# Next wave's score products in TensorE's last three slots, and the second head's tiles taken from wide to narrow

**Trace summary.** How to read it: one execution, slowest core, us unless ns; L and a number is a source line. 1 busy time by engine, 2 the same in 40 slices (tenths; PEclk the granted TensorE clock), 3 DMA queues, 4 the chain that set the end, 5 groups by cost and what they waited for, 6 DMA issues and landing times.

```text
span 4338.9 us, 75651 instructions
## 1 busy us (share of the span) xinstructions
PE 3356.3 (77%) x20024; PEld 1488.1 (34%) x20241; DVE 2766.7 (64%) x6637; ACT 2114.4 (49%) x4642; POOL 1897.1 (44%) x4116
## 2 busy tenths in 40 slices
PE   6878999998765567676676777767677778899998
PEld 3433333333332223233332333333233333334443
DVE  4656666663365878778787787878778783860001
ACT  0103444444114878677776777777777751000000
POOL 7777777777873434343443434343343420000000
PEclk8778999999876678678776777777777777999999
DMA  3234232221232000000000000000000003010003
GB/s 84 64 71 69 52 60 52 49 50 48 72 83 64 9 20 17 15 19 12 21 11 20 11 20 17 15 19 12 20 11 20 12 5 107 29 42 0 0 0 87
DMA packets 296046, 150.70 MB, mean 35 GB/s; under 512 B 235072, under 2 KB 256576, under 8 KB 295520
## 3 DMA queue, kind: packets, MB, share of 16 engines
q1 hardware_dynamic: 288352, 122.91, 13.2%
q0 software_dynamic: 7168, 22.03, 1.8%
HBM read 102.12 MB, written 41.94 MB: 33 GB/s over the span
## 4 chain that ended last, share of the span: by engine, by line
issue 29%; POOLq 16%; PE 15%; POOL 6%; DVE 6%; DVEq 2%; DMA 1%; SPq 1%; ACT 0%; ACTq 0%
POOLq L852 7%; PE banks L1613 5%; PE banks L1624 4%; PE banks L1535 2%; PE banks L267 2%; POOL pmove L839 2%; POOLq L840 1%; POOL pgap L848 1%; POOLq L847 1%; POOLq L845 1%; DVE w_down L1666 1%; DVE down_above L1660 1%; POOLq L856 1%; POOL pflag L836 1%; POOLq L854 1%
## 5 line engine op out<-in xcount | busy, mean ns | idle before, releaser
L779 ACT ACTIVATE junk<-S,probe 128x256 bf16<-128x256 f32 (+6 forms) x1568 | 1277.8, 821 | 119.8 <-POOLq L893 85.9
L652 PE MATMUL banks<-K,Q 128*128 128x512 bf16 (+3 forms) x1348 | 506.4, 420 | 471.6 <-DVE y L943 240.3
L919 DVE TENSOR_SCALAR_CACHE_REDUCE S<-banks 128x640 f32<-128x640 f32 (+7 forms) x512 | 381.9, 753 | 147.4 <-PE banks L655 147.1
L898 POOL TENSOR_TENSOR probe<-excess,cnt 128x7 f32<-128x7 f32 x192 | 39.1, 203 | 958.5 <-ACT junk L779 957.6
L1363 ACT ACTIVATE gPT<-banks 128x1024 f32<-128x1024 f32 x320 | 299.4, 936 | 301.8 <-PE banks L1281 190.7
L788 ACT ACTIVATE PT<-banks 128x512 f32<-128x512 f32 (+1 forms) x640 | 347.6, 543 | 194.4 <-PE banks L703 185.0
L1613 PE MATMUL banks<-ffn_x,w_gu 128*128 128x512 f32 x896 | 397.4, 603 | 45.0 <-DVE h L1679 32.8
L943 DVE TENSOR_SCALAR_CACHE_REDUCE y<-S,probe 128x256 bf16<-128x256 f32 (+6 forms) x448 | 393.7, 879 | 48.5 <-issue 2.7
L719 PE MATMUL banks<-PT,V 128*32 128x128 f32 x4608 | 317.9, 322 | 94.1 <-ACT PT L788 68.8
L951 DVE MAX8 top<-banks 128x8 f32<-128x256 f32 (+6 forms) x448 | 371.6, 830 | 27.5 <-issue 16.9
L652 PEld LDWEIGHTS banks<-K,Q 128*128 128x128 bf16 x1472 | 154.3, 115 | 665.7 <-DVE y L943 267.5
(11 more groups left out here) (219 smaller groups left out, 5948.1 us busy)
## 6 DMA issues: line engine op xcount, KB each, us to landing
gQ<-qkT SPq DMA_DIRECT2D x128, 128.0 KB, 4.1
Q<-qkT SPq DMA_DIRECT2D x256, 64.0 KB, 2.1
qkT<-parts SPq DMA_DIRECT2D x96, 160.0 KB, 2.4
o<-attended SPq DMA_DIRECT2D x32, 256.0 KB, 3.1
K<-qkT SPq DMA_DIRECT2D x256, 32.0 KB, 2.0
gate_up_weights<-dq_res POOLq DMA_DIRECT2D x32, 224.0 KB, 2.4
w_gu<-gate_up_weights SPq DMA_DIRECT2D x14, 512.0 KB, 7.9
xin<-in_x SPq DMA_DIRECT2D x16, 256.0 KB, 2.8
```

Source lines behind the costliest of these rows:

```text
L652: mm = nc.tensor.matmul(ps[:, lo:hi], b["Q", k][:, r, j * P:(j + 1) * P], b["K", k][:, lo:hi], start=True, stop=not (diagonal or lacking i ...
L779: nc.scalar.activation(b["junk", (m + k) % 2][:, 0:width(j)], b["S", k % 2][:, r, x:x + width(j)], ACT.Sign, bias=b["probe", k % 2][:, r, ...
L919: dve.tensor_scalar(b["S", k % 2][:, r, x:x + width(j)], score_ps(n)[:, 0:width(j)], 1.0, None, ALU.mult, ALU.max, accum_out=b["max", k % ...
```

**Starting point.**

| | before |
|---|---|
| median of 3 runs | 4334.63 us (4329.17 to 4338.93) |
| profiled execution | 4340.44 us, span 4338.9 us |
| granted TensorE clock, mean | 0.826 |
| busy, whole span: PE / DVE / ACT / POOL | 77% / 64% / 49% / 44% |

**Reference program.**

```python
qi, ki = jnp.arange(Sq), jnp.arange(Sq)
causal_future = qi[:, None] < ki[None, :]
draft = jnp.einsum('bhqd,bhkd->bhqk', qr, kr) + jnp.where(causal_future, neg, 0.0)
_, draft_indices = jax.lax.top_k(draft, num_remain)              # num_remain = 128
mask = mask.at[b_idx, h_idx, s_idx, draft_indices].set(0.0)
mask = jnp.where(causal_future, neg, mask)
scores = jnp.einsum('bhqd,bhkd->bhqk', qr, kr) / np.sqrt(HD) + mask
out = jnp.einsum('bhqk,bhkd->bhqd', jax.nn.softmax(scores, axis=-1), v)
```

**Change tried.** The order of the 14 tested tiles changes for the second head, from j = 1 ... 7 to j = 7 ... 1, in ScalarE's signed counts and in VectorE's window, with TensorE's products for it. The wait at the start of a head's seven counts is put at the first in order instead of at j = 1. The score tiles 8 and 9 move from the last slot into the one before it, and tiles 12 to 15 from the first two slots of the next turn into the last slot.

```diff
-        TESTED = [(r, j) for r in range(2) for j in range(1, NB)]
+        TESTED = [(0, j) for j in range(1, NB)] + [(1, j) for j in reversed(range(1, NB))]
...
-        STORES_AT = {NSTEP - 3: range(0, 4), NSTEP - 2: range(4, 8), NSTEP - 1: range(8, 12)}
-        LATE_STORES_AT = {0: range(12, 14), 1: range(14, NTILE)}
+        STORES_AT = {NSTEP - 3: range(0, 4), NSTEP - 2: range(4, 10), NSTEP - 1: range(10, NTILE)}
...
-                    if before and following and i in LATE_STORES_AT:
-                        for n in LATE_STORES_AT[i]:
-                            stored_scores(n, w + 1, (k + 1) % PAIR_BUFFERS, store_tile(w - 1))
...
-                if j == 1:
+                if m % (NB - 1) == 0:
```

**Effect.** The kernel now needs 1.5% less time.

The changed kernel takes 4263.81 us (median of 4 runs, 4260.56 to 4273.03), against 4331.9 us of the kernel before that ran beside it: a ratio of 0.9846, 95% interval 0.9823 to 0.9869, 68 us less.

The account below looks back on a forecast made before the run. The prediction took VectorE to set the pace. It summed 82 us from the late tiles, less 5 for tiles 8 and 10 and 39 for the order, to 38 us less: 4297 us, range 4250 to 4340.

Parts of the forecast that it names:

- Where the gain comes from: VectorE's stores: about 82 us of waiting for TensorE's score products belong to late tiles 12 and 14; the change removes it.
- Why those tiles were late: Next turn's first two slots: tiles 12 and 14 wait 1.26 and 3.12 us behind value products needing ScalarE's exponentials.
- Tiles 8 and 10: VectorE's stores: 10 us saved at tile 8, against a wait of 0.5 us at wider tile 10, 15 us in all.
- The price of the order: Second head, wide tiles first: first store tile up to 2 us later, felt in some turns; 1.3 us a turn, 39 us.
- wide tiles in VectorE's window: Second head's window: wide tiles come first, so TensorE reaches its middle slots later; part of the 39 us.
- wide counts ahead of ScalarE's last exponentials: ScalarE's wide counts, 1142 ns against 500 ns, fall just ahead of the last exponentials before the stores; within the 39 us.
- ScalarE's slack: Next turn's value products start 5 to 7 us later; ScalarE's wait, 9.1 us at the longest, should take that up.

**Why the prediction was right, and where it was off.**

It forecast 38 us less and the change brought 68. The main cause of the gain is the one it named, the wait for the score tiles 12 to 15; two of its other terms were too pessimistic, and one reason was misread. The turns run in a loop of four, passed seven times, and that matters below.

- *Where the gain comes from.* It said that VectorE sets the pace and loses 82 us to the score tiles 12 to 15, which TensorE made only in the next turn's first slots. That is the main cause of the measured time. The waits at tiles 12 and 14 added up to 85.6 us (54.2 + 31.4) and are 0 after the change, and a kernel in which only these four tiles were moved into the last slot gained 90 us of 4344, ratio 0.9792 (0.9772 to 0.9812). The 82 us came out right because they were what is left of the whole wait of 137.3 us; the one turn that it read, with 1.26 and 3.12 us at these tiles, was not typical and would have given 131 us over 30 turns.
- *Why those tiles were late.* It said that they stood behind value products that need ScalarE's exponentials. This step is half wrong. It holds for the third of the loop's four turns, where TensorE waited 2.92 us for an exponential and tile 14 with it (20.9 us over seven passes), and less for the first (8.6 us). The largest waits, 5.2 to 5.9 us at tile 12 in the fourth turn, came from TensorE's jump at the end of its loop: in one of them it stood 3.68 and 1.31 us with no engine to wait for, just ahead of the tile; the fourth turn of the last pass, with no jump behind it, had 0.70 us. With only TensorE's loop written out, the kernel before took 37 us less (0.9907, 0.9882 to 0.9932), and that turn fell from 73.6 to 67.8 us. The moved tiles are made ahead of the jump; the gap is still there after the change (2.81 and 2.36 us), where it costs VectorE little: its idle time ahead of the next reciprocals, which wait for TensorE, is 2.2 us in that turn and 1.7 to 1.9 us in the other three. The Trainium skill, page "Runtime: NRT & Kernel Launch", section "Instruction fetch mechanics", states that a taken branch to a target outside the two pages at hand forces a fetch of that page before the engine goes on; the trace agrees, as the gap of 3.68 us with the jump has a packet of the instruction queue q8 in it, and with the loop written out there is neither gap nor packet.
- *Tiles 8 and 10.* It expected the wait to move from tile 8 (10 us saved) to the wider tile 10 (15 us lost). Tile 8's 8.8 us went, and tile 10 waits 0.2 us in all: a term of 15 us that did not come. In the turns of the loop TensorE was through with the slot's value and score products before VectorE came for tile 10: in one of them its products for that tile began at 2268.11 us and VectorE took it at 2269.11 us without a wait.
- *The price of the order.* It put 39 us, 1.3 us in every turn, on taking the second head from wide to narrow, for wide tiles in VectorE's window that TensorE and ScalarE would come behind, and for wide counts ahead of ScalarE's last exponentials. The mechanism came in part, the size did not: this is the term that was most mis-sized. The exponential that TensorE needs before it makes tile 0, that of its slot 17, does start 1.2 to 2.0 us later after VectorE's choice in every turn of the loop (3.9 us before, 5.1 to 6.0 now). But VectorE feels it mostly in the third turn, where tile 0 waits 1.0 to 1.6 us, 10.1 us in all; the other three turns have a gap of VectorE's own ahead of the first mask of some 3.6 us, against 1.34 us in the third, and no wait at tile 0. On one chip the changed kernel took 4263.89 us and the same kernel with the window in the old order 4247.56 us: a price of 16 us. Of its two named reasons only one is borne out, TensorE's and ScalarE's wait for the window's wide tiles. The wide counts ahead of the last exponentials cost nothing that shows: with the counts alone in the new order the ratio was 0.9785, as with the old order throughout, 0.9784, and slot 17's exponential started 3.9 us after the choice in both. The window alone in the new order was not run, so it stays open whether its price needs the counts beside it.
- *ScalarE's slack.* It said that value products starting later in the next turn would be taken up by ScalarE's wait. They started 6 to 7 us later, as it said (5 to 7), and it did take them up: ScalarE's wait for the value products fell from 283.3 to 89.9 us, that for the score products rose from 157.2 to 306.4 us, and in the turns VectorE waits 6.6 us in all for ScalarE.

The sum as measured: the waits that went with the moved score tiles (at 8, 12 and 14) are 8.8 + 54.2 + 31.4 = 94.4 us, and the kernel with these tiles moved and the old order kept took 95 us less than the one before. Against that stand 16 us for the new order where both kernels ran on one chip, or 27 us where they ran on different ones (95 - 68); each comparison is good to some 10 us. The change itself was measured twice, at 68 and 75 us (4339.07 - 4263.89).

**What to carry to other kernels.**

Where one engine sets the pace and takes its input in order from another, put the producer's work ahead of whatever the producer may stand at: the next stage's waits, and the jump at the end of its loop. When a loop body holds several turns, read every turn of it, since a mean hides that one has the jump in it and another the least slack. A change of two parts is to be priced part by part: here one part alone was worth 95 us, and the other took some of it back.

**What the runs showed of the hardware that was not expected.**

A loop's jump on TensorE left it without work for about 5 us (3.68 and 1.31 us before the change, 2.81 and 2.36 after it), with no engine holding it up, and each of these jumps has a packet of 0.02 MB of the instruction queue q8 in its first gap. Written out as 28 turns the gaps and these packets went, and no others of that size came in their place at that point.

VectorE has a gap of its own ahead of the first mask, where it branches over a part that is left out: 3.5 to 3.8 us in the loop's first, second and fourth turn and 1.34 us in its third. In the kernels before and after the change each of the long gaps has one packet of another instruction queue, q14, in it, about 1.7 us after it begins, and the short ones have none: in the changed kernel q14 has one packet from 2320.27 to 2323.84 us, a gap of 3.57 us, and none from 2254.81 to 2256.15 us, one of 1.34 us. This suggests that the short gap is the one with no code to fetch; no run was made to test it, nor to find why it is the third turn that has none. In the changed kernel the page puts 58.5 us of these gaps down to TensorE, but they are as long as in the kernel before (3.57 us and 3.54 us in a fourth turn), where it puts them down to no engine.
